# Six weight splits shared between GpSimd and ScalarE in a graph attention and expert kernel

### Which function is being tuned?

```python
def gnn(inp, adj, W, a, wtrans):
    h = inp @ W
    e = leaky_relu(h @ a[:F] + (h @ a[F:]).T, 0.2)
    att = softmax(where(adj > 0, e, NEG_INF), axis=1)
    neg = -softmax(where(adj > 0, -e, NEG_INF), axis=1)
    return elu(concatenate([att @ inp, neg @ inp], axis=1) @ wtrans)

def ffn(x, ...):
    flat = layernorm(x) * ln_scale + ln_bias
    out_shared = swiglu(flat @ shared_in_w.T) @ shared_out_w.T + shared_out_b
    # the better group of two, softmax over its 4 experts, the best 2, renormalised
    h_expert = swiglu(flat @ expert_in_w.T)          # one hidden layer for all experts
    routed = cnt @ expert_out_bias
    for e in range(8):
        routed = routed + comb[:, e:e+1] * (h_expert @ expert_out_weight[e].T)
    return out_shared + routed

x = x + gnn(layernorm(x), adj, W, a, wtrans)
x = x + ffn(layernorm(x))
```

### What was edited?

ScalarE makes the high part and the in-place scaling of the six pieces that GpSimd split alone; GpSimd keeps the difference. In GpSimd's order the split of piece 2 moves behind tile 0's shift column, and the split of piece 4 behind the low part of unit 1. ScalarE's two passes stand at six places of its own order.

```diff
--- before.py
+++ after.py
@@ -241,7 +241,8 @@
         w_hi = sem("w_hi")
         w_lo = sem("w_lo")
         w_lo_pool = sem("w_lo_pool")
-        w_pool_chain = sem("w_pool_chain")
+        w_hi_pool = sem("w_hi_pool")
+        w_scaled = sem("w_scaled")
         bias_done = sem("bias_done")
         ln_scaled = sem("ln_scaled")
 
@@ -509,14 +510,8 @@
 
             def weight_split(n):
                 _, hi, lo = weights[n]
-                k = 2 * BY_POOL.index(n)
-                pool.wait_ge(staged[n % STAGES], 16 * (n // STAGES + 1))
-                st = stage[:, n % STAGES, :]
-                nc.gpsimd.tensor_scalar(flat_free(hi), st, W_SCALE, 1.0, ALU.mult, ALU.mult).then_inc(w_pool_chain, 1)
-                pool.wait_ge(w_pool_chain, k + 1)
-                nc.gpsimd.tensor_scalar(st, st, W_SCALE, 1.0, ALU.mult, ALU.mult).then_inc(w_pool_chain, 1)
-                pool.wait_ge(w_pool_chain, k + 2)
-                nc.gpsimd.tensor_tensor(flat_free(lo), st, flat_free(hi), ALU.subtract).then_inc(w_lo_pool, 1)
+                pool.wait_ge(w_scaled, BY_POOL.index(n) + 1)
+                nc.gpsimd.tensor_tensor(flat_free(lo), stage[:, n % STAGES, :], flat_free(hi), ALU.subtract).then_inc(w_lo_pool, 1)
 
             def lows(t, u):
 
@@ -546,16 +541,16 @@
                     weight_split(12)
                 rstd(t)
 
-            weight_split(2)
             pool.wait_ge(sums_ready, 1)
             pool.wait_ge(wa_ready, 1)
             nc.gpsimd.memset(p_hi.rearrange("p u s (j i) -> p (u s j) i", i=P)[:, :, R:P], 1.0)
             nc.gpsimd.memset(p_lo.rearrange("p u s (j i) -> p (u s j) i", i=P)[:, :, R:P], 0.0).then_inc(pads, 1)
             pool.wait_ge(mcol_ready, 1)
+            weight_split(2)
             weight_split(3)
             lows(0, 0)
+            lows(0, 1)
             weight_split(4)
-            lows(0, 1)
             lows(0, 2)
             weight_split(5)
             rstd(0)
@@ -585,6 +580,15 @@
                 src, hi, _ = weights[n]
                 act.wait_ge(staged[n % STAGES], 16 * (n // STAGES + 1))
                 nc.scalar.activation(flat_free(hi), stage[:, n % STAGES, :], ACT.Copy, scale=W_SCALE).then_inc(w_hi, 1)
+
+            def weight_scaled(n):
+                _, hi, _ = weights[n]
+                k = BY_POOL.index(n)
+                st = stage[:, n % STAGES, :]
+                act.wait_ge(staged[n % STAGES], 16 * (n // STAGES + 1))
+                nc.scalar.activation(flat_free(hi), st, ACT.Copy, scale=W_SCALE).then_inc(w_hi_pool, 1)
+                act.wait_ge(w_hi_pool, k + 1)
+                nc.scalar.activation(st, st, ACT.Copy, scale=W_SCALE).then_inc(w_scaled, 1)
 
             def normalise(t):
 
@@ -687,6 +691,7 @@
                 exps(t, 1)
                 highs(t, 1)
                 if first:
+                    weight_scaled(10)
                     weight_hi(11)
                 route_exp(f)
                 tanhs(f, 0)
@@ -699,6 +704,7 @@
                 highs(t, 2)
                 if first:
                     weight_hi(13)
+                    weight_scaled(12)
                 tanhs(f, 1)
                 if not first:
                     cnt_copy(f)
@@ -724,6 +730,7 @@
             act.wait_ge(s_mm, 1)
             nc.scalar.activation(s_row[:, 0:512], s_ps, ACT.Copy, scale=1.0 / (X_SCALE * W_SCALE)).then_inc(rows_done, 1)
             v_high(0)
+            weight_scaled(2)
             act.wait_ge(t_rows_tr, 1)
             nc.scalar.activation(t_rows[:, :], t_rows_ps[0:3, 0:NP], ACT.Copy).then_inc(t_rows_done, 1)
             v_high(1)
@@ -734,6 +741,7 @@
             mrow_copy(0)
             v_high(3)
             ramps(0, 4, 8)
+            weight_scaled(3)
             v_high(4)
             exps(0, 0)
             highs(0, 0)
@@ -744,6 +752,7 @@
             highs(0, 1)
             v_high(7)
             ramps(0, 8, T)
+            weight_scaled(4)
             v_high(8)
             bias_high()
             weight_hi(7)
@@ -753,6 +762,7 @@
             v_high(10)
             mask(1)
             ramps(1)
+            weight_scaled(5)
             mrow_copy(1)
             elu_part(0)
             rest_of_s()
```

### What did one profiled run look like?

The page is one execution under the profiler, slowest core; times in us unless marked ns, Lnnn a source line. Parts: engine busy times, 40 slices in busy tenths (PEclk is TensorE's granted clock), DMA queues, the critical chain, the costliest instruction groups (busy, mean ns, idle before and its releaser), DMA issues.

```text
span 363.1 us, 7731 instructions
## 1 busy us (share of the span) xinstructions
PE 334.9 (92%) x2984; PEld 241.9 (67%) x2984; DVE 283.1 (78%) x734; ACT 202.3 (56%) x385; POOL 154.8 (43%) x143
## 2 busy tenths in 40 slices
PE   0899997299689999999999999999999999999996
PEld 0666564088349759669679579589488487597563
DVE  5836576899988968968978979779779779685564
ACT  2563887395438638538447467377287286361130
POOL 6640587058435416426336236146055055152120
PEclk9998999659999999999999999999999999999999
DMA  7931692802002003002002002002002000000000
GB/s 220 309 113 56 195 208 62 245 2 74 2 1 78 13 0 91 3 12 77 2 15 76 2 14 76 0 18 76 0 16 70 1 16 2 0 19 2 2 14 15
DMA packets 10393, 19.91 MB, mean 55 GB/s; under 512 B 1972, under 2 KB 7332, under 8 KB 10356
## 3 DMA queue, kind: packets, MB, share of 16 engines
q1 hardware_dynamic: 10356, 19.41, 18.9%
HBM read 18.01 MB, written 1.39 MB: 53 GB/s over the span
## 4 chain that ended last, share of the span: by engine, by line
PE 79%; DVE 10%; issue 3%; POOL 3%; ACT 3%; DMA 1%; SPq 0%; DVEq 0%
PE psum L1260 14%; PE psum L1296 10%; PE psum L1300 10%; PE psum L1297 10%; PE psum L1224 6%; PE psum L1219 6%; PE psum L1220 6%; PE psum L1207 3%; PE psum L1190 2%; PE psum L1162 2%; PE psum L1155 2%; DVE work L896 1%; DMA xall<-x 1%; PE psum L1277 1%; PE psum L1281 1%
## 5 line engine op out<-in xcount | busy, mean ns | idle before, releaser
L524 POOL TENSOR_TENSOR work<-work 128x992 f16<-128x992 f32 (+3 forms) x33 | 71.0, 2152 | 39.5 <-ACT work L633 39.5
L1296 PE MATMUL psum<-ew,h_hi 128*128 128x512 f16 x176 | 66.7, 379 | 3.5 <-ACT h_hi L661 2.8
L1297 PE MATMUL psum<-ew,h_hi 128*128 128x512 f16 x176 | 66.7, 379 | 0.0
L1260 PE MATMUL psum<-flat_hi,in_lo 128*128 128x124 f16 (+1 forms) x352 | 60.3, 221 | 0.0
L1260 PE MATMUL psum<-flat_lo,in_hi 128*128 128x124 f16 (+1 forms) x352 | 60.2, 221 | 0.0
L1260 PE MATMUL psum<-flat_hi,in_hi 128*128 128x124 f16 (+1 forms) x352 | 60.2, 221 | 0.0
L1219 PE MATMUL psum<-v_hi,work 128*128 128x257 f16 x242 | 54.9, 273 | 0.0
L1220 PE MATMUL psum<-v_lo,work 128*128 128x256 f16 x242 | 54.8, 273 | 0.0
L533 POOL TENSOR_TENSOR h_lo<-hid,h_hi 128x496 f16<-128x496 f32 (+1 forms) x22 | 30.4, 1380 | 35.0 <-ACT h_hi L661 35.0
L1300 PE MATMUL psum<-ew,h_lo 128*128 128x512 f16 x176 | 45.2, 379 | 0.0
L1012 DVE SCALAR_TENSOR_TENSOR acc_o<-psum,comb,acc_o 128x256 f32<-128x256 f32 x43 | 20.8, 483 | 28.8 <-PE psum L1300 28.5
(11 more groups left out here) (185 smaller groups left out, 687.4 us busy)
## 6 DMA issues: line engine op xcount, KB each, us to landing
adj_sb<-adj SPq DMA_DIRECT2D x11, 592.4 KB
stage<-ex_out SPq DMA_DIRECT2D x8, 512.0 KB, 4.8
out<-acc_o SPq DMA_DIRECT2D x11, 112.0 KB
xall<-x SPq DMA_DIRECT2D x1, 1120.0 KB
xall<-x SPq DMA_DIRECT2D x2, 512.0 KB, 5.2
stage<-sh_in SPq DMA_DIRECT2D x2, 512.0 KB, 9.7
stage<-ex_in SPq DMA_DIRECT2D x2, 512.0 KB, 10.8
adj_sb<-adj SPq DMA_DIRECT2D x10, 63.5 KB
```

Source lines behind the costliest of these rows:

```text
L524: nc.gpsimd.tensor_tensor(scored(p_lo[:, u], t, u), scored(prob[:, u % 2], t, u), scored(p_hi[:, u], t, u), ALU.subtract).then_inc(plo_don ...
L1260: ins = mm(bank[:, c * P:c * P + rows(t)], lhsT=a[:, w, k, cols], rhs=b[:, k, 0:rows(t)], start=(n == 0), stop=(n == len(terms) - 1))
L1296: mm(bank, lhsT=h_hi[:, 1, k, :], rhs=ew[:, 0, k, cols], start=(k == 0), stop=False)
L1297: mm(bank, lhsT=h_hi[:, 1, k, :], rhs=ew[:, 1, k, cols], start=False, stop=False)
```

### What were the times without the change?

| | |
|---|---|
| median of 3 runs | 364.55 us (364.41 to 364.88) |
| the profiled execution | 364.94 us, span 363.1 us |
| mean granted TensorE clock | 0.976 |
| TensorE busy | 334.9 us (92%) |
| VectorE busy | 283.1 us (78%) |
| ScalarE busy | 202.3 us (56%) |
| GpSimd busy | 154.8 us (43%) |

### Did it help?

Change in run time: +0.68%.

| | before | after |
|---|---|---|
| median of 6 runs | 364.48 us | 366.98 us (366.00 to 368.49) |
| ratio, 95% interval | | 1.0068 (1.0052 to 1.0085) |
| the profiled execution | 364.94 us, span 363.1 us | 367.03 us, span 365.2 us |
| ScalarE busy | 202.3 us | 213.6 us |
| GpSimd busy | 154.8 us | 138.9 us |

What follows compares the result with a forecast made beforehand. In the first 105 us no engine was taken as full; a relay of ScalarE, VectorE, GpSimd and TensorE leads. +1.8 +1.3 -1.0 = +2.1 us gave 366.6 us, 8 times in 10 between 363.6 and 369.4 us.

Steps and rivals of the forecast that it cites:

- ScalarE would become the limit of tile 0 in place of GpSimd: Tile 0: GpSimd's wait at the second unit, some 2.8 us behind its input, goes, but ScalarE is then the limit.
- The last value copy 3.6 us later: Tile 0, copy at 58.03 us: three splits add 6.3 us, ScalarE idled 0.85 and 1.83 us, so 3.6 us later.
- VectorE's weight difference gives 1.8 us back: Behind the last value copy: 3.04 us beside GpSimd's fourth split, 1.22 us in an earlier one, so 1.8 us return.
- tile 1 starts 1.8 us later: Start of tile 1: the copy's 3.6 us delay and the 1.8 us returned by VectorE's weight difference leave +1.8 us.
- The tanh 1.3 us later through the pair of piece 10: Tile 1: ScalarE's two passes for weight 10 stand ahead of the tanh; 2.1 less 0.8 is 1.3 us more.
- About 1 us back in tile 1: Fewer GpSimd passes disturb VectorE's small operations and the gated expert half; estimated at 1 us back.

Runs made afterwards that it cites:

- part of tile 1 alone: The kernel before with ScalarE's high-part and scale passes for pieces 10 and 12 only, pieces 2 to 5 staying with GpSimd: 364.81 us, ratio 1.0001.
- part of tile 0 alone: The changed kernel with pieces 10 and 12 split by GpSimd in three passes as before, pieces 2 to 5 as changed: 366.64 us, ratio 1.0059.

### Why the total was right and two of its steps were not

**The main cause.** The kernel became 2.5 us slower because ScalarE's six passes for the pieces 2, 3 and 4 lie on the chain of tile 0, which before ran through GpSimd and one of its splits there instead. From ScalarE's first to its last copy of tile 0's values out of PSUM it took 24.30 us instead of 21.82 us, 2.48 us more. With the three scale passes among the six cut to an eighth the stretch took 22.07 us, and the changed kernel 364.75 us instead of 366.98 us.

A second thing moved without changing the total much. GpSimd's difference of piece 5 used to stop VectorE's low part of weight piece 7 (3.04 us, undisturbed 1.2 us); now it stops VectorE's clamp ahead of the elu exponential (2.02 us, undisturbed 0.29 us). Both lie on the path. With this difference cut to an eighth the changed kernel took 365.29 us instead of 366.98 us, and the kernel before 362.94 us instead of 364.69 us, its median beside that run: each pays about 1.7 us for this one operation. With the cut in both, the change still costs 2.35 us.

The two profiled executions add up so: +2.16 us at the last value copy, -1.81 us at VectorE's low part of piece 7, -0.21 us on the rest of the way, which gives +0.14 us at the shift column of tile 1; then +1.73 us at the clamp and +0.04 us, which gives +1.91 us at the first scores of tile 1, of 2.1 us at the end.

**ScalarE would become the limit of tile 0 in place of GpSimd.** Right. Between 36 and 58 us it was busy for 21.22 us instead of 17.80 us. GpSimd had begun the low part of the second attention unit 2.8 us behind its input, held by its own split; that wait went. But the input itself now came 2.05 us later from ScalarE (52.74 instead of 50.69 us), so this low part began only 0.7 us earlier, at 52.82 instead of 53.52 us.

**The last value copy 3.6 us later, from 6.3 us of passes less 2.7 us of idle time.** This is the copy that VectorE's low part of piece 7 stands behind. The mechanism was right and the size was not: it came 2.16 us later. The passes cost 6.1 us of ScalarE's queue (starts of 36.39 to 38.43, 43.66 to 45.69 and 53.99 to 56.03 us). The term that was mis-sized is the idle time: beside the gaps of 0.85 and 1.83 us, smaller ones at the other copies were filled as well, 3.6 us in all instead of 2.7 us (6.1 us less the 2.48 us by which the stretch grew). Another 0.3 us need not be an effect of the change: the stretch began that much earlier in this execution, and among the executions of the changed kernel and of its variants with cut passes its start differs by up to 1.15 us.

**VectorE's weight difference gives 1.8 us back.** Right: its low part of piece 7 took 3.04 us before and 1.23 us after. With GpSimd's difference of piece 5 cut to an eighth in the kernel before it took 1.34 us, and the kernel 362.94 us instead of 364.69 us.

**So tile 1 starts 1.8 us later.** The number came out, 1.91 us, by luck. The prediction had 3.6 us at the copy less 1.8 us. With the copy only 2.16 us late, 1.8 us regained and 0.2 us less on the rest of the way, the shift column of tile 1 was just 0.14 us late. The prediction stopped at the place that the difference of piece 5 left and did not ask where it would land. It landed at 68.75 us, and the clamp ahead of elu, started at 69.00 us, took 2.02 us instead of 0.29 us. So about 1.7 us too much for the way up to the column (1.8 us expected, 0.14 us measured) cancelled against 1.7 us for a stall that the prediction put at nothing.

The Trainium skill, "SBUF — State Buffer", section "Who interferes with whom", says that a VectorE instruction in one of its two-port modes contends with GpSimd for a shared port pair, that the one who issues first gets the pair for its whole instruction and that the other fully blocks; it says too that a VectorE instruction with two inputs in SBUF contends with a GpSimd instruction that reads SBUF. The trace agrees in both stalls: GpSimd's difference began 0.25 us ahead of the clamp and 0.42 us ahead of the low part of piece 7, which has two inputs in SBUF, and the clamp ended 0.15 us behind GpSimd's end at 70.87 us. No run here shows which mode the clamp was in. The same section says that a VectorE instruction with at most one SBUF input, outside the two-port modes, does not contend; here the value parts that read PSUM and one SBUF tile took 0.69 us at 40.26 us, beside GpSimd's difference from 38.67 to 40.80 us, and 0.69 us at 60.81 us beside GpSimd's low part of the scores from 60.37 to 61.98 us, as they did elsewhere, so the trace agrees with that too.

**The tanh 1.3 us later through the pair of piece 10.** Right: from the first scores to the gated half it was 10.93 us against 9.61 us, in the changed kernel and in the one that had only tile 1's part.

**About 1 us back in tile 1.** The size came out, 1.15 us, though the 1 us was an estimate that no row stood behind: 1.32 us late at the gated half became 0.17 us by the flat activation, 34.32 us from the scores against 34.15 us. Part of the reason was right: VectorE's next weight difference took 1.22 instead of 1.55 us and a small step on the expert counts 0.17 instead of 0.94 us. The gated expert half, which the prediction counted on as well, took 0.67 us in both kernels. With the part of tile 1 alone the kernel took 364.81 us, a ratio of 1.0001 (0.9991 to 1.0010), and with the part of tile 0 alone 366.64 us.

**What stays open.** The two moves in GpSimd's order were not run apart from the new division of work. ScalarE's high-part passes were not cut; that they cost their time as the scale passes do is argued from their place on the same chain. By the medians the part of tile 0 alone (1.95 us) and the part of tile 1 alone (0.07 us) add to 2.0 us, and the whole measured 2.5 us, but the six runs of the changed kernel spread over 2.5 us (366.00 to 368.49 us), and the intervals of the whole and of tile 0's part overlap.

### What carries over to other kernels?

Work taken from an engine that is behind its input costs time if the engine that takes it has less idle time on the same way than the new passes need. Here 6.1 us of passes found 3.6 us of gaps: count all of them, the small ones too, and expect the relay to move to the engine that took the work. When an operation of GpSimd is moved in time, look at what VectorE runs at the new place as well as at the old one: a 2.1 us difference can stop a short step that stands there. What such an operation costs depends on what it meets: the difference of piece 5 cost 1.75 us at its old place and 1.69 us at its new one, and beside VectorE steps that read PSUM and one SBUF tile no stall is seen.

### What did the runs show of the hardware?

The stalled VectorE operation need not be a long one. A step on 128x2 elements in the shift column of tile 2 took 1.99 us beside GpSimd's difference of piece 12 (99.39 to 101.52 us), and its neighbour, which found GpSimd done, 0.22 us. Timeline of VectorE, then of GpSimd, in the kernel after:

```profile
99.55 1.99 DVE L889 SCALAR_TENSOR_TENSOR stat<-stat 128x2 f32<-128x2 f32 x1
101.58 0.22 DVE L891 SCALAR_TENSOR_TENSOR stat<-stat,slope_s,signs 128x2 f32<-128x2 f32 x1
...
99.39 2.13 POOL L514 TENSOR_TENSOR ew<-stage,ew 128x1024 f16<-128x1024 f32 x1
```

In the kernel before, GpSimd's three passes of piece 12 stood there. Timeline of VectorE, then of GpSimd:

```profile
97.37 0.90 DVE L879 SCALAR_TENSOR_TENSOR stat<-stat 128x2 f32<-128x2 f32 x1
98.30 1.09 DVE L881 SCALAR_TENSOR_TENSOR stat<-stat,slope_s,signs 128x2 f32<-128x2 f32 x1
...
98.34 1.05 POOL L517 TENSOR_SCALAR stage<-stage 128x1024 f32<-128x1024 f32 x1
```

The same two steps took 0.90 and 1.09 us, and each ended when a GpSimd pass ended (98.26 and 99.39 us), so VectorE was let in between two passes. By the recorded starts the second step began 0.04 us ahead of the pass that it ended with, and was stopped all the same. From the first of the two steps to the shift column it was 2.06 us with the two scale passes there (97.37 to 99.43 us) and 2.28 us with the one difference (99.55 to 101.83 us): taking the two passes away gave nothing here. The third pass of before, the difference, met the clamp instead, which took 0.61 us, against 0.29 us after.

The stall goes both ways. In the kernel before, a VectorE weight difference that ran from 49.50 to 51.57 us was still at work when GpSimd began the difference of piece 4 at 50.58 us; this one took 2.98 us, against 2.12 us for the same shape at 39.28 us, and it lay on the chain. After, both are undisturbed, at 1.22 and 2.13 us.
